# Setup as steps of the first batch, first weights in column halves, and separate step lists for the first and last batches

### What is the reference?

```python
# layer 0, per batch
qh, kh, vh = x @ wq + bq, ctx @ wk + bk, ctx @ wv + bv          # wq, wk, wv: 256 x 1024, split in 16 heads of 64
w = softmax(qh @ kh.T / sqrt(64) + fside + fside)               # fside: 16 x 16 x 256 x 256
x = layernorm0((w @ vh) @ wo + bo + x)                          # wo: 1024 x 256
# layer 1, per batch; mha masks zero rows and, by the zeros of the first row of scores, whole columns
x1 = layernorm(x + mha(x, x, Wq1, Wk1, Wv1, causal=True))       # steps a.*
x2 = layernorm(x1 + mha(x1, ctx, Wq2, Wk2, Wv2, causal=False))  # steps b.*
x  = layernorm(x2 + relu(x2 @ fc1.T + b1) @ fc2.T + b2)         # steps f.*
```

### Which lines change?

All in the order of the steps and in the setup; the arithmetic of a batch stays as it is.

1. The list is made of three parts: `HEAD` (the first two batches and part of the third, the number behind the colon is the batch itself), the passes of a reordered `SCHEDULE` without the steps that the other two hold, and `TAIL` (the number counts back from the last batch).
2. The four weights of layer 0 are loaded and split in eight halves, in the order q, k (columns 0 to 511), v, v, q, k (columns 512 to 1023), wo, wo, as steps `w.c0` to `w.c3`, behind the loads of the first x and context. PE waits for the halves that a step reads: two for `x.qk0` to `x.qk3`, four for `x.v`, six for `x.qk4` on.
3. The staging places of the weights change, so that the ring of biases is free, and two fside loads stand between the halves.
4. bv @ wo is taken with bv's columns as they are (one output row), in the step `w.bo`, and a second matmul with ones spreads the row; the sixteen ACT copies that widened bv are gone. The row is added to x in `w.rs`.
5. The smaller weights are loaded in `w.ld` and split one by one in `w.s0` to `w.s7`.

```diff
 SCHEDULE = """
-a.A4:1 x.ex4 a.mT0:1 a.A5:1 x.sc5 x.rc4 x.wg0 x.wg1 f.h:3 a.mx0:1 x.ex5 x.rc5 x.wg2 x.wg3 a.Bt0:1 a.sm0:1
-a.Bt1:1 a.sm1:1 x.tn4 b.T:2 f.o:3 x.qk7 x.tn5 b.cT:2 b.q:2 a.Bw0:1 a.Bt2:1 a.sm2:1 a.A6:1 a.Bt3:1 a.sm3:1
...
-x.qk2:-1 b.Bt1:2 b.mx1:2 b.Bt2:2 x.pr1 b.ld:1 b.Bt3:2 b.Bw0:2 x.rc1:-1 b.Bt4:2 b.Bt5:2 b.Bw1:2 x.ln b.Bt6:2
-b.Bt7:2 x.v0:-1 x.v1:-1 a.n:1 x.n a.T b.Bw2:2 x.tn0:-1 x.qk3:-1 x.tn1:-1 a.q a.k x.sc2:-1 a.qs0 x.sc3:-1
-x.ex2:-1 x.rc2:-1 a.first b.Bw3:2 a.ks0 x.qk4:-1 b.z:2 x.ex3:-1 x.qk5:-1 x.v2:-1 x.tn2:-1 x.rc3:-1 a.len a.v
-a.qs1 b.n:2 a.ks1 x.v3:-1 a.A0 a.A1 a.A2 x.tn3:-1 a.A3 x.sc4:-1 f.T:2 x.qk6:-1
+x.ex4 a.A4:1 f.h:3 x.tn3 a.mT0:1 a.A5:1 a.mx0:1 x.rc4 x.wg1 x.wg2 b.T:2 x.qk6 f.o:3 a.Bt0:1 a.Bt1:1 a.sm0:1
+x.sc5 x.tn4 x.wg3 b.cT:2 a.sm1:1 b.q:2 x.ex5 a.A6:1 a.A7:1 x.rc5 a.Bt2:1 b.k:2 x.qk7 a.Bw0:1 a.mT1:1 a.Bt3:1
...
+b.mx1:2 x.ex1:-1 x.pr1 x.qk2:-1 b.Bt2:2 b.Bt3:2 x.ln b.Bw0:2 x.rc1:-1 b.Bt4:2 x.qk3:-1 b.Bt5:2 b.Bw1:2 x.n
+f.st:3 x.v0:-1 a.T b.Bt6:2 b.Bt7:2 b.Bw2:2 x.tn0:-1 x.tn1:-1 a.q a.k a.qs0 a.n:1 x.v1:-1 a.first b.Bw3:2
+x.sc2:-1 a.ks0 x.ex2:-1 x.sc3:-1 a.len x.qk4:-1 x.rc2:-1 b.z:2 x.ex3:-1 x.v2:-1 a.qs1 x.qk5:-1 b.n:2 x.tn2:-1
+a.v a.A0 a.ks1 a.A1 x.rc3:-1 x.v3:-1 a.A2 f.T:2 a.A3 x.sc4:-1 x.wg0:-1
 """.split()
+HEAD = """
+x.ld x.in w.c0 x.qk0 w.c1 x.qk1 x.sc0 x.ex0 x.rc0 x.sc1 x.v0 w.c2 w.c3 x.v1 x.tn0 x.v2 x.qk2 x.ex1 w.ld x.v3
+x.qk3 w.bo x.rc1 x.sc2 x.ex2 x.rc2 x.qk4 x.tn1 x.wg0 x.sc3 x.wg1 x.tn2 x.ex3 x.rc3 w.s0 x.ld:1 w.rs x.wg2 w.s1
+x.sc4 x.qk5 w.s2 x.tn3 x.ex4 x.rc4 x.sc5 x.qk6 x.ex5 x.rc5 x.tn4 x.sc6 x.qk7 x.tn5 w.s3 x.wg3 x.sc7 x.ex6
...
+x.ex4:2 x.rc4:2 x.sc5:2 x.qk6:2 x.wg2:2 a.Bt0:1 a.sm0:1 a.Bt1:1
+""".split()
+TAIL = """
+x.ex3:1 b.z:4 a.qs1:2 x.rc2:1 x.rc3:1 x.qk4:1 x.qk5:1 a.v:2 a.ks1:2 x.v2:1 a.A0:2 a.A1:2 x.v3:1 x.tn2:1 b.n:4
...
+b.mT0:1 b.A5:1 b.A6:1 b.mx0:1 b.A7:1 a.Bw3 b.v:1 b.Bt0:1 f.st:2 a.z b.mT1:1 b.Bt1:1 b.Bt2:1 b.mx1:1 b.Bt3:1
+b.Bw0:1 b.Bw1:1 a.n b.T b.cT b.Bt4:1 b.q b.Bt5:1 b.Bt6:1 b.k b.Bw2:1 b.Bt7:1 b.first b.qs0 b.Bw3:1 b.ks0 b.qs1
+b.len b.z:1 b.v b.n:1 b.A0 b.ks1 b.A1 b.A2 b.A3 b.A4 f.T:1 b.mT0 b.A5 b.A6 b.mx0 b.A7 f.h:1 b.Bt0 b.Bt1 b.mT1
+b.Bt2 f.o:1 b.Bt3 b.mx1 b.Bw0 b.Bt4 f.n:1 b.Bt5 b.Bw1 b.Bt6 b.Bt7 b.Bw2 f.st:1 b.Bw3 b.z b.n f.T f.h f.o f.n
+f.st
+""".split()
...
-        first = next(k for k, (s, _) in enumerate(self.order) if s[0] == "a")
-        self.order.insert(first, ("w.in", 0))
+        first, last = pairs(HEAD), [(s, batches - 1 - left) for s, left in pairs(TAIL)]
+        listed = {*first, *last}
+        self.order = first + [(s, i - lag) for i in range(min(lags), batches + max(lags)) for s, lag in lagged
+                              if 0 <= i - lag < batches and (s, i - lag) not in listed] + last
...
# SP
+            def first_weights(j):
+                load_weight(0)
+                load_weight(1)
+                load_column(bq_col, "bq", qk_bias_in)
+                load_column(bk_col, "bk", qk_bias_in)
+                load_weight(2)
+                bias(0, 0)
+                load_weight(3)
+                bias(1, 0)
+                for n in range(4, 8):
+                    load_weight(n)
...
# PE
-            pe.wait_ge(split_ready, len(weight_list))
...
             def queries_keys_x(j, p):
                 use = f"x.qk{p}", j
+                if j == 0:
+                    pe.wait_ge(split_ready, 2 if p < 4 else 6)
...
+            def output_bias(j):
+                pe.wait_ge(split_ready, len(weight_list))
+                pe.wait_ge(bv_step, 2)
+                w = wait_work_free(pe, ("w.bo0", 0))
+                terms = [(j, a, b) for j in range(E0 // P) for a, b in ((0, 0), (0, 1), (1, 0))]
+                for k, (j, a, b) in enumerate(terms):
+                    ins = t.matmul(w[0:1, 0:D], bv_parts[a][:, j:j + 1], Wo[b][:, j, :], start=k == 0, stop=k == len(terms) - 1)
+                filled(ins, ("w.bo0", 0))
...
+                filled(t.matmul(w[:, 0:D], ones[0:1, :], bvo_row, start=True, stop=True), ("w.bo1", 0))
```

More of the change, by code:

```diff
@@ new lines @@
+x.in:1 x.pr0 x.ex7 x.rc6 w.s4 x.rc7 x.wg4 w.s5 x.wg5 x.ld:2 x.qk0:1 x.tn6 w.s6 x.qk1:1 x.wg6 w.s7 x.tn7
+x.sc0:1 x.wg7 x.sc1:1 x.ex0:1 x.rc0:1 x.pr1 x.ex1:1 x.ln x.qk2:1 x.tn0:1 w.in x.rc1:1 x.qk3:1 x.n a.T x.sc2:1
+x.tn1:1 a.q a.k x.sc3:1 x.v0:1 a.first x.ex2:1 x.qk4:1 x.ex3:1 x.rc2:1 x.v1:1 x.rc3:1 a.qs0 a.ks0 x.tn2:1
+x.v2:1 a.len a.qs1 x.v3:1 x.tn3:1 a.A0 x.sc4:1 a.A1 x.wg0:1 a.A2 a.A3 a.ks1 x.ex4:1 a.v x.wg1:1 x.qk5:1
+x.rc4:1 x.wg2:1 a.mT0 x.sc5:1 x.ex5:1 a.A4 x.wg3:1 x.qk6:1 a.mx0 a.Bt0 a.Bt1 a.A5 a.sm0 a.sm1 x.qk7:1 x.tn4:1
@@ new lines @@
+a.Bw0 x.rc5:1 a.A6 a.Bt2 a.sm2 a.A7 x.sc6:1 x.tn5:1 a.Bt3 a.sm3 a.mT1 x.ex6:1 a.mx1 x.rc6:1 x.pr0:1 x.wg4:1
+a.Bt4 x.sc7:1 x.in:2 a.sm4 a.Bw1 x.ex7:1 x.wg5:1 a.Bt5 x.rc7:1 x.qk0:2 a.Bt6 x.tn6:1 a.sm5 x.qk1:2 a.sm6
+x.sc0:2 a.Bw2 a.Bt7 x.tn7:1 x.ex0:2 x.sc1:2 a.sm7 x.qk2:2 x.wg6:1 b.ld x.wg7:1 a.Bw3 x.rc0:2 a.z x.pr1:1
+x.ex1:2 x.qk3:2 x.ln:1 x.rc1:2 x.n:1 x.tn0:2 x.v0:2 x.v1:2 a.T:1 x.tn1:2 x.sc2:2 a.q:1 x.sc3:2 x.ex2:2 a.k:1
+x.qk4:2 x.ex3:2 a.qs0:1 x.rc2:2 a.first:1 x.v2:2 a.n x.qk5:2 x.rc3:2 x.v3:2 a.len:1 a.ks0:1 a.qs1:1 a.ks1:1
@@ new lines @@
+x.rc5:1 x.ld a.sm1:2 b.k:3 x.qk7:1 x.sc6:1 a.A6:2 a.Bw0:2 a.A7:2 a.sm2:2 x.tn5:1 a.Bt3:2 b.qs0:3 a.mT1:2
+a.sm3:2 a.mx1:2 x.sc7:1 x.ex6:1 x.in x.ex7:1 x.rc6:1 b.first:3 x.pr0:1 x.wg4:1 a.Bw1:2 a.Bt4:2 a.Bt5:2 x.wg5:1
+x.qk0 a.sm4:2 b.ks0:3 a.sm5:2 a.Bt6:2 b.A0:3 b.A1:3 x.qk1 x.tn6:1 x.rc7:1 a.Bw2:2 a.Bt7:2 a.sm6:2 b.qs1:3
+b.A2:3 x.wg6:1 b.A3:3 b.ks1:3 a.sm7:2 a.Bw3:2 x.sc0 b.mT0:3 x.tn7:1 a.z:2 b.len:3 b.mx0:3 x.wg7:1 x.ex0 b.A4:3
+x.v0 f.n:4 x.sc1 x.qk2 b.A5:3 b.Bt0:3 x.rc0 x.pr1:1 x.ln:1 x.ex1 b.Bt1:3 b.v:3 x.n:1 x.rc1 x.v1 b.A6:3 b.A7:3
@@ new lines @@
+b.Bw0:3 x.tn0 a.T:1 x.v2 x.tn1 b.mT1:3 a.n:2 a.q:1 b.mx1:3 b.Bt2:3 a.k:1 b.Bt3:3 x.sc2 x.v3 a.first:1 x.ex2
+x.qk3 a.qs0:1 a.ks0:1 x.rc2 x.wg0 x.wg1 b.Bt4:3 b.Bw1:3 b.Bt5:3 x.qk4 x.sc3 b.Bt6:3 b.Bt7:3 a.len:1 a.qs1:1
+a.ks1:1 b.Bw2:3 f.st:4 a.A0:1 a.A1:1 a.A2:1 x.ex3 b.Bw3:3 a.A3:1 x.rc3 a.v:1 x.tn2 b.z:3 x.tn3 a.mT0:1 x.sc4
+b.n:3 x.qk5 x.ex4 a.mx0:1 x.qk6 a.A4:1 a.A5:1 f.T:3 x.rc4 x.wg2 a.Bt0:1 x.sc5 a.A6:1 x.ex5 b.ld:2 f.h:3
+a.sm0:1 a.Bt1:1 a.sm1:1 x.rc5 x.wg3 a.A7:1 a.Bt2:1 b.T:2 a.Bw0:1 a.mT1:1 a.Bt3:1 a.mx1:1 x.tn4 a.sm2:1 x.tn5
@@ new lines @@
+f.o:3 b.cT:2 x.sc6 b.q:2 x.qk7 b.k:2 a.sm3:1 x.pr0 b.qs0:2 f.n:3 x.ex6 b.first:2 a.Bw1:1 a.Bt4:1 x.rc6 a.Bt5:1
+x.wg4 a.sm4:1 x.sc7 a.sm5:1 a.Bt6:1 x.wg5 a.Bt7:1 a.Bw2:1 b.ks0:2 b.qs1:2 b.ks1:2 x.ex7 a.sm6:1 b.A0:2 b.A1:2
+b.A2:2 x.rc7 x.tn6 b.A3:2 b.A4:2 b.A5:2 x.wg6 b.mT0:2 x.tn7 b.mx0:2 b.A6:2 x.wg7 a.sm7:1 b.A7:2 b.len:2 f.st:3
+a.Bw3:1 a.z:1 b.Bt0:2 x.pr1 x.ln b.v:2 b.Bt1:2 b.Bt2:2 x.n b.Bt3:2 b.mT1:2 a.T b.Bw0:2 b.mx1:2 a.q a.k b.Bw1:2
+b.Bt4:2 b.Bt5:2 a.first b.Bt6:2 a.qs0 b.Bt7:2 a.ks0 a.n:1 a.len b.Bw2:2 b.Bw3:2 b.z:2 a.A0 b.n:2 a.A1 a.v
@@ new lines @@
+f.T:2 a.A2 a.A3 b.ld:1 f.h:2 a.qs1 a.ks1 a.mT0 b.T:1 a.mx0 a.A4 f.o:2 a.Bt0 a.Bt1 a.Bt2 b.cT:1 a.A5 b.q:1 a.A6
+a.A7 a.sm0 b.k:1 a.sm1 a.Bt3 a.mT1 a.mx1 a.sm2 b.qs0:1 b.first:1 a.Bw0 a.Bt4 b.len:1 a.sm3 a.Bw1 a.sm4 b.ks0:1
+f.n:2 a.Bt5 b.ld a.sm5 a.Bt6 a.Bt7 b.qs1:1 b.A0:1 b.A1:1 b.A2:1 a.sm6 b.A3:1 b.ks1:1 a.Bw2 b.A4:1 a.sm7
+b.mT0:1 b.A5:1 b.A6:1 b.mx0:1 b.A7:1 a.Bw3 b.v:1 b.Bt0:1 f.st:2 a.z b.mT1:1 b.Bt1:1 b.Bt2:1 b.mx1:1 b.Bt3:1
+b.Bw0:1 b.Bw1:1 a.n b.T b.cT b.Bt4:1 b.q b.Bt5:1 b.Bt6:1 b.k b.Bw2:1 b.Bt7:1 b.first b.qs0 b.Bw3:1 b.ks0 b.qs1
@@ L95, in __init__, with pairs @@
     def __init__(self, batches):
-        lagged = [(t.split(":") + ["0"])[:2] for t in SCHEDULE]
-        lagged = [(s, int(lag)) for s, lag in lagged]
+        def pairs(tokens):
+            return [(t.split(":")[0], int((t.split(":") + ["0"])[1])) for t in tokens]
+        lagged = pairs(SCHEDULE)
         self.batches = batches
         lags = [lag for _, lag in lagged]
-        self.order = [(s, i - lag) for i in range(min(lags), batches + max(lags)) for s, lag in lagged
-                      if 0 <= i - lag < batches]
-        first = next(k for k, (s, _) in enumerate(self.order) if s[0] == "a")
+        first, last = pairs(HEAD), [(s, batches - 1 - left) for s, left in pairs(TAIL)]
+        listed = {*first, *last}
+        self.order = first + [(s, i - lag) for i in range(min(lags), batches + max(lags)) for s, lag in lagged
+                              if 0 <= i - lag < batches and (s, i - lag) not in listed] + last
         self.at = {step: k for k, step in enumerate(self.order)}
-        self.order.insert(first, ("w.in", 0))
+        steps = {(s, j) for s, _ in lagged for j in range(batches)} | {(s, j) for s, j in pairs(HEAD) if s[0] == "w"}
+        assert set(self.order) == steps and len(self.order) == len(steps)
         self.work, self.scores, self.pairs, self.norms, self.casts = map(
@@ L152, in check @@
             ordered(("a.n", j - NX), ("x.ld", j))
+        ordered(("w.c0", 0), ("x.qk0", 0))
+        ordered(("w.c1", 0), ("x.v0", 0))
+        ordered(("w.c2", 0), ("x.qk4", 0))
```

(83 more changed lines are left out.)

57 lines of the change are left out of this document (34 added, 23 removed).

### What does the profiler show before the change?

One profiled execution on the slowest core, in us unless ns is written; L12 is line 12 of the kernel. 1 busy time (PEld: TensorE's weight loads), 2 busy tenths in 40 slices (PEclk: granted clock), 3 DMA queues, 4 the chain that ended last, 5 costly groups with the idle time before them and its releaser, 6 DMA issues.

```text
span 1570.8 us, 37039 instructions
## 1 busy us (share of the span) xinstructions
PE 1432.2 (91%) x13400; PEld 1161.0 (74%) x13400; DVE 1156.5 (74%) x3522; ACT 955.0 (61%) x2221; POOL 469.3 (30%) x886
## 2 busy tenths in 40 slices
PE   2979999999999999999999999999999999997744
PEld 2777778878787877878787887877787787876543
DVE  2455567987878786987878697887878688787664
ACT  3866566666666756666666666666676666653302
POOL 2323231332324232332334233232433233231100
PEclk9999999999999999999999999999999999998766
DMA  6353453434444343534544342544534253432220
GB/s 181 95 158 100 125 153 114 133 104 150 144 143 144 110 141 92 164 118 136 157 130 141 114 144 81 151 149 137 156 111 145 86 152 118 136 124 91 89 88 8
DMA packets 164978, 196.94 MB, mean 125 GB/s; under 512 B 15024, under 2 KB 151488, under 8 KB 164800
## 3 DMA queue, kind: packets, MB, share of 16 engines
q1 hardware_dynamic: 164800, 194.58, 41.0%
HBM read 138.69 MB, written 55.57 MB: 124 GB/s over the span
## 4 chain that ended last, share of the span: by engine, by line
PE 74%; DVE 7%; DMA 6%; POOL 5%; ACT 3%; issue 2%; SPq 2%; DVEq 0%; POOLq 0%; ACTq 0%
PE SC L1093 32%; PE SC L1164 8%; PE SC L1179 6%; PE SC L1332 6%; PE SC L1151 5%; PE SC L1313 4%; PE SC L1274 3%; POOL ring L651 3%; PE SC L1277 3%; DMA scratch<-qk_parts 2%; PE SC L1344 2%; PE SC L1115 2%; PE SC L1285 2%; DVE ring L874 1%; DMA max_scratch<-rows 1%
## 5 line engine op out<-in xcount | busy, mean ns | idle before, releaser
L651 POOL TENSOR_SCALAR ring<-ring,rec 128x256 f32<-128x256 f32 x512 | 253.5, 513 | 636.3 <-DVE rec L882 634.8
L996 DVE TENSOR_REDUCE neg_max<-SC 128x3 f32<-128x384 f32 (+1 forms) x512 | 285.1, 617 | 56.2 <-PE SC L1277 44.0
L731 ACT ACTIVATE ring<-ring,low 128x256 f32<-128x256 f32 x512 | 253.4, 499 | 92.2 <-DVE low L874 92.2
L752 ACT ACTIVATE PT<-SC 128x768 f32<-128x768 f32 (+1 forms) x256 | 223.9, 922 | 69.1 <-PE SC L1313 68.6
L874 DVE CUSTOM_DVE_ANT_0 ring<-SC,ring 128x256 f32<-128x256 f32 x512 | 182.4, 418 | 38.4 <-DMA ring<-in_fside 32.2
L739 ACT ACTIVATE PT<-SC 128x1024 f32<-128x1024 f32 x128 | 131.3, 1027 | 57.8 <-PE SC L1164 56.2
L1164 PE MATMUL SC<-ident,ring 128*128 128x128 f32 x1024 | 137.8, 278 | 0.4 <-POOL ring L651 0.4
L1332 PE MATMUL SC<-PT,V 128*32 128x256 f32 (+1 forms) x2048 | 126.7, 366 | 10.7 <-POOL PT L659 8.7
L1151 PE MATMUL SC<-KT,QT 64*128 64x256 f32 x1024 | 130.7, 389 | 0.1
L1179 PE MATMUL SC<-PT,V 128*64 128x256 f32 x1024 | 128.1, 388 | 0.0
L1313 PE MATMUL SC<-QS,KS 50*128 50x256 f32 (+3 forms) x1024 | 102.2, 303 | 25.0 <-DMA QS<-max_scratch 14.9
(11 more groups left out here) (192 smaller groups left out, 3778.4 us busy)
## 6 DMA issues: line engine op xcount, KB each, us to landing
ring<-in_fside SPq DMA_DIRECT2D x128, 512.0 KB, 3.9
scratch<-qk_parts SPq DMA_DIRECT2D x192, 256.0 KB, 3.2
QS<-scratch SPq DMA_DIRECT2D x64, 384.0 KB, 3.2
KS<-scratch SPq DMA_DIRECT2D x64, 384.0 KB, 4.1
c_nat<-in_ctx SPq DMA_DIRECT2D x32, 256.0 KB, 3.7
x_nat<-in_x SPq DMA_DIRECT2D x16, 256.0 KB, 4.2
out<-xb SPq DMA_DIRECT2D x16, 256.0 KB, 2.5
KS<-drop_scratch SPq DMA_DIRECT2D x128, 4.0 KB
```

Source lines behind the costliest of these rows:

```text
L651: ins = g.tensor_scalar(s, s, rec0[:, p % NR, a, qh:qh + 1], 1.0, ALU.mult, ALU.mult)
L731: ins = s.activation(s_, s_, ACT.Exp, bias=low[:, p % NR, a, qh:qh + 1], scale=-1.0, accum_out=sums[:, p % NR, a, qh:qh + 1])
L752: s.activation(PTa[:, n % NPT, :, cols], slot_of(pair)[:, :, cols], ACT.Exp, scale=scale)\
L996: v.tensor_reduce(out=neg_max[:, 0:blocks, 8 * (p // 4) + 4 * gr + p % 4], in_=w[:, gr, 0:blocks * width] .rearrange("p (h t) -> p h t", h ...
```

### How long did it take before?

| what | before |
| --- | --- |
| time, median of 3 runs (lowest to highest) | 1578.43 us (1574.93 to 1579.04) |
| the profiled execution: its time, its span | 1572.54 us, 1570.8 us |
| PE busy, share of the span | 1432.2 us, 91% |
| PE weight loads | 1161.0 us, 74% |
| DVE busy | 1156.5 us, 74% |
| ACT busy | 955.0 us, 61% |
| POOL busy | 469.3 us, 30% |
| DMA, share of 16 engines on the large queue | 41.0% |
| share of the chain that ended last: PE, DVE, DMA | 74%, 7%, 6% |

### What was expected?

TensorE was taken to set the pace in the middle (970.88 of 1000 us busy), leaving gains only at the two ends: 1578.43 - 21 (start) - 16 (end) = 1541 us, range 1522 to 1561.

### Did it help?

Faster: a run takes 2.7% less time than it did.

The kernel after takes 1533.61 us (median of 4 runs, 1530.55 to 1535.64) against 1576.68 us before in the same session: a ratio of 0.9731, 95% interval 0.9697 to 0.9764, which is 42 us less. The profiled execution took 1535.64 us with a span of 1533.9 us; the span before was 1570.8 us, so the two traces show 36.9 us of the difference.

A forecast was written before the change was run, and what follows sets the result against it.

The forecast's parts named there:

- the start: Up to the first batches, where TensorE waits: 21 us less, from an earlier first query matmul and spread smaller weights, less a give-back.
- the end: Last batch: its query parts come near 1491 us, 20 us earlier, counted as 16 us because a feed-forward must still fit.
- the middle: Reordered passes between the ends: TensorE busy 970.88 of 1000 us, under 3% to win, put at nothing.
- 22 us for the early first matmul: Start: first query matmul at 12 us instead of 34.47 us, needing only x, context and two weight halves.
- 6 us given back: Start: loads of the other weights and of fside then compete, so 6 us of the lead are lost.
- 5 us for the smaller weights: Start: the block of smaller weights, where TensorE stood idle 5.5 us of 20, is spread out, winning 5 us.
- fside had held TensorE for 3.83 us: Start of the kernel before: a reading that fside held TensorE for 3.83 us, cited for the competing loads.
- the last b's query parts 20 us earlier: End: query parts of the last b near 1491 us instead of 1511.25 us, no longer behind the previous batch's feed-forward.
- 4 us for the feed-forward that moves in behind them: End: the previous batch's feed-forward must still fit among the last b's steps, so 16 us count instead of 20.
- the round trip of the parts through scratch: End: claimed covered, since the last batch's b.T, b.q and b.k stand amid the score turns of the one before.
- The way to slower: Middle: new list opens a wait in every pass, costing 92 us, ending at about 1633 us; slower given 0.04.
- a wait of the fside kind: Middle: a 3.83 us wait of TensorE, two of them in each of some twelve passes in the slower case.

### Why was the prediction right, and which of its terms were not?

The forecast of 1541 us, 37 us less than the 1578.43 us it started from, stands against 1533.61 us, 42 us less by the ratio. TensorE idles 49.3 us less over the span (138.6 us before, 89.3 us after), and the place of the work in the list is what did it: with the arithmetic of a batch unchanged, the order and the setup took the time away. The two new ends with the old middle list between them took 1554.73 us (ratio 0.9861, 22 us less than before); the new middle list between these ends gave the other 20 us. The forecast put 21 us into the start, 16 us into the end and nothing into the middle.

Below, the time at which DVE first normalises a batch's layer 0 output serves as a landmark of that batch. By these landmarks the two traces put 19.1 us ahead of the fourth batch, 9.1 us into the ten passes (one batch each) that follow, and 8.7 us behind the 14th. That the middle would give nothing is the step that failed. That the sum still came out, 37 us forecast and 36.9 us in the traces, is in part luck: the middle's 9.1 us stand in for the 7.3 us that the end fell short and the 1.9 us that the start did.

- **The middle was put at nothing, because TensorE is busy for 971 of 1000 us there.** It gave 9.1 us in the ten passes of the two traces, and with the old list in its place the whole kernel took 20 us more. In a pass of the kernel before at full clock TensorE is idle for 2.2 of 89.3 us. The largest single wait there is for the maxima of layer 1's scores, which come back through memory (waits of TensorE before from 200 to 1380 us: us in total, times, longest us):

```profile
PE SC L1313 <- DMA QS<-max_scratch: 11.7, 13, 1.4
PE SC L1313 <- DVE ctx_T_lo L889: 6.5, 13, 0.5
PE SC L1332 <- POOL PT L659: 5.3, 8, 1.6
PE SC L1115 <- DMA x_nat<-in_x: 4.4, 7, 0.9
```

The same view of the kernel after, in which line 1396 is the old 1313 and line 1360 multiplies the stacked keys:

```profile
PE SC L1360 <- DMA KS<-scratch: 8.6, 12, 1.2
PE SC L1360 <- DVE T2x_lo L891: 1.6, 5, 0.4
PE SC L1396 <- DMA QS<-max_scratch: 1.5, 3, 0.9
```

The wait for the maxima has gone from 11.7 to 1.5 us, a new one for the stacked keys of 8.6 us has come, and idle time of TensorE in these 1180 us falls from 31.3 to 18.3 us. A pass has 1.2 us less idle time and 0.6 us more busy time: 88.7 us instead of 89.3 to 89.4. Less than 3% idle was read as nothing to win, but 0.7 us a pass adds up to 7 of the 9.1 us in ten passes. The other 2 us come from single slower passes, such as one of 90.84 us at a granted clock of 0.98 in the kernel before, while the kernel after had none there. Alone, in a kernel that also begins and ends by this list, it showed nothing (1580.26 us against 1581.39 us before): there the first batch's layer 0 came 3.6 us later, two of the ten passes took 91.88 and 90.44 us so that the ten gained only 0.8 us, and the stretch from the 14th batch on took 5 us more.

- **The start was put at 21 us: 22 us for the early first matmul, 6 us given back, 5 us for the smaller weights.** It measured 19.1 us at the fourth batch, and the first query matmul, forecast at 12 us, ran at 11.87 us. The parts were otherwise: with all of layer 0's setup put back ahead of the first query matmul (33.52 us) only 9.2 us went, not 16; with the smaller weights split in one block 3.4 us, not 5; and with the old middle list behind the new start 4.9 us. The give-back was undersized, and for another reason than the loads of fside: queries, keys and values of later heads and the bv product stand on TensorE ahead of the third of the eight pairs of heads, so that a lead of 22.6 us at the first matmul is 10.7 us where that pair's scores meet their bias (39.19 us against 49.88 us) and 8.6 us at the end of the first layer 0. The forecast's reading that fside had held TensorE for 3.83 us was wrong as well: DVE waited for that load, while TensorE worked 19.55 of the 20 us around it (the window in the kernel before):

```profile
40.00:60.00 20.00, 19.55 (x138) 16.33 (x137) 6.40 (x36) 17.00 (x48) 7.36 (x16) 1.00 0.28 81
```

  With only the splits of the weights put ahead, the first scores came 8 us later and the fourth batch 1.2 us: inside that lead there was slack. With the bv product put ahead as well it is the 9.2 us, so 8.0 us come from TensorE no longer waiting for all the weights before its first query matmul.

- **The end was put at 16 us: the last b's query parts 20 us earlier, 4 us for the feed-forward that moves in behind them.** Counted from the last a, both terms held: 19.2 us earlier (12.5 us after the turn of the last a output instead of 31.7 us), and 3.3 us longer from there to the end. With these steps put behind the feed-forward of the batch before again, the query parts came 39.3 us after that turn, the rest up to the end took 60.0 us, about as long as after, and the kernel took 1563.93 us. So the end does follow the place of the query parts; the size of this run (24.4 us in the end) is no measure of the gain, for its parts come 7.6 us later than those before. One reason in the forecast held only in part: the round trip of the parts through scratch is not covered. From the low parts to the first product with the stacked keys it takes 11.7 us (12.0 us before), and TensorE stands idle for 3.6 us of it instead of 6.1 us. The end as a whole gave less, 8.7 us after the 14th batch in the two traces (three other kernels with the new list and tail were 2 to 3 us quicker there) and 8.5 us when the new tail was put into the kernel before alone, because the last two batches reach that point later: from the 14th to the 16th batch's layer 0 it takes 177.6 us where it took 171.3 us.

- **The way to slower, a wait of the fside kind in every pass, did not come.** In the passes of the kernel after TensorE is idle for about 1 us. A wait of that kind did come in single passes of another kernel with this list (see the last section).

What stays open. By the ratios of the timed runs the setup's place is worth 18 us and the spread of the smaller weights 10 us; by the fourth batch's landmark 9.2 and 3.4 us. In the traces of those two kernels 6.4 and 5.7 us of the difference lie in the ten passes, although their list is the same: some of them take 90 to 92 us, and the ten passes of the kernel after, at 886.8 us, are the shortest of the six kernels with this list (up to 897.9 us). Whether the kernel after is spared such passes by its ends or by chance, no run shows; and the intervals of the ratios reach 4 to 6 us to either side. Nor does a run show how the 10 us in the joints of the old middle list with the new ends divide between the order of the steps and the PSUM slots, which are handed out in that order. The loads in halves and the sixteen dropped ACT copies (3.2 us in the chain before) were not put back alone.

### What carries over to other kernels?

An engine that is 97% busy leaves little in a pass and still a good deal in a run: count the idle time by pass and multiply it by the passes before putting a term at zero. A sum that comes out says little of its terms: here the middle made up for what the end lacked. An early first instruction is worth what is left of the lead at the next common point further down, here 8.6 of 22.6 us at the end of the first batch's layer 0, so read the next waits of each engine in list order behind it. When a kernel runs from one list of steps, its parts are not additive: a middle that gives 20 us between the right ends gave nothing measurable without them.
